# Key gathers of the first cache pair split from its values, keys turned ahead of queries, and rotation products kept in PSUM, in an eight-core attention block

**Profiler page.** One profiled execution on the slowest core, in us unless ns is written; L12 is line 12 of the kernel. 1 busy time (PEld: TensorE's weight loads), 2 busy tenths in 40 slices (PEclk: granted clock), 3 DMA queues, 4 the chain that ended last, 5 costly groups with the idle time before them and its releaser, 6 DMA issues.

```text
span 183.7 us, 3012 instructions; the slowest of 8 cores (179.6 to 183.7 us)
## 1 busy us (share of the span) xinstructions
PE 168.6 (92%) x990; PEld 147.8 (80%) x990; DVE 140.1 (76%) x317; ACT 125.4 (68%) x292; POOL 97.5 (53%) x102
## 2 busy tenths in 40 slices
PE   5979848949998899999999999999999999999993
PEld 5979748838896688888888988898889888878983
DVE  2272366498998989798889879987998499788942
ACT  2040226657699879788978898798968867889420
POOL 6604507552826880797179627432652346838860
PEclk9999999995799999999999999999999999999999
DMA  2997939999853693548345834463354313100001
GB/s 33 273 305 245 267 120 257 292 324 363 247 120 114 235 275 112 183 152 266 94 179 172 259 115 145 142 201 120 109 193 155 114 43 136 41 0 0 0 4 57
DMA packets 9023, 29.67 MB, mean 161 GB/s; under 512 B 1392, under 2 KB 1776, under 8 KB 9008
## 3 DMA queue, kind: packets, MB, share of 16 engines
q1 hardware_dynamic: 7056, 22.99, 39.3%
q0 software_dynamic: 1952, 6.49, 12.6%
HBM read 29.21 MB, written 0.26 MB: 160 GB/s over the span
## 4 chain that ended last, share of the span: by engine, by line
PE 45%; DVE 27%; DMA 9%; ACT 8%; issue 7%; POOL 2%; DVEq 0%; ACTq 0%
PE ps_a L1086 6%; PE ps_t L1094 5%; DVE wol L670 5%; PE ps_a L203 5%; DMA probs<-in_w,rows_at 4%; DVE ptl L670 4%; DVE probs L826 4%; PE ps_a L205 4%; PE ps_a L204 4%; DMA cache<-in_kv,rows_at 3%; ACT pth L468 3%; PE ps_o L203 3%; PE ps_o L205 3%; PE ps_o L204 3%; PE ps_s L203 3%
## 5 line engine op out<-in xcount | busy, mean ns | idle before, releaser
L516 ACT ACTIVATE probs<-probs,shift 128x640 f32<-128x640 f32 x32 | 26.8, 838 | 6.7 <-DVE shift L759 6.7
L759 DVE CUSTOM_DVE_ANT_0 probs<-ps_s,mask,rq 128x640 f32<-128x640 f32 x32 | 26.8, 875 | 1.7 <-PE ps_s L205 1.7
L670 DVE TENSOR_TENSOR ptl<-ps_t,pth 128x512 fp32r<-128x512 f32 x37 | 24.6, 686 | 3.3 <-ACT pth L468 3.2
L468 ACT ACTIVATE pth<-ps_t 128x512 fp32r<-128x512 f32 x37 | 21.4, 604 | 7.2 <-PE ps_t L1094 7.2
L314 POOL TENSOR_TENSOR wql<-ring,wqh 128x1024 fp32r<-128x1024 f32 x8 | 19.9, 2483 | 9.9 <-ACT wqh L468 9.9
L317 POOL DMA_INDIRECT cache<-in_kv,rows_at x16 | 18.5, 1154 | 10.9 <-PE ps_a L955 7.3
L314 POOL TENSOR_TENSOR wol<-ring,woh 128x1024 fp32r<-128x1024 f32 x7 | 17.2, 2458 | 9.7 <-ACT woh L468 9.6
L1094 PE MATMUL ps_t<-ident,probs 128*128 128x128 f32 x148 | 20.9, 273 | 0.8 <-DVE ptl L670 0.8
L203 PE MATMUL ps_s<-kth,qth 128*128 128x384 f32 (+1 forms) x64 | 21.0, 327 | 0.6 <-DVE qtl L670 0.5
L1094 PEld LDWEIGHTS ps_t<-ident,probs 128*128 128x128 f32 x148 | 17.8, 140 | 4.2 <-DVE ptl L670 1.2
L205 PE MATMUL ps_s<-kth,qtl 128*128 128x384 f32 (+1 forms) x64 | 20.6, 322 | 0.0
(11 more groups left out here) (188 smaller groups left out, 449.1 us busy)
## 6 DMA issues: line engine op xcount, KB each, us to landing
ring<-in_pieces SPq DMA_DIRECT2D x42, 512.0 KB, 4.7
x0t<-in_x_t SPq DMA_DIRECT2D x1, 256.0 KB, 4.6
cache<-in_kv,rows_at POOLq DMA_INDIRECT x16, 6.4
b_sb<-in_b SPq DMA_DIRECT2D x1, 256.0 KB, 3.7
out<-x1t SPq DMA_DIRECT2D x2, 128.0 KB, 1.8
qsin<-in_norm_w SPq DMA_DIRECT2D x1, 128.0 KB
probs<-in_w,rows_at POOLq DMA_INDIRECT x4, 8.5
tables<-in_inv_freq SPq DMA_DIRECT2D x1, 32.0 KB
```

Source lines behind the costliest of these rows:

```text
L468: return nc.scalar.activation(out_ap, in_ap, ACT.Copy).then_inc(s, 1)
L516: nc.scalar.activation(row, row, ACT.Exp, bias=shift[:, par, h:h + 1], scale=-1.0, accum_out=rows[:, par, h:h + 1]).then_inc(exp_done, 1)
L670: return nc.vector.tensor_tensor(out_ap, in_ap, hi_ap.bitcast(F32), ALU.subtract).then_inc(s, 1)
L759: last = nc.vector.tensor_tensor_reduce(probs[:, par, h, :], ps_s[:, at_s:at_s + KEYS], mask[:, :], rq[:, par, h:h + 1], 3.0e38, ALU.add, ...
```

**Starting point.**

| what | value |
|---|---|
| time, median of 3 (lowest to highest) | 186.76 us (186.35 to 187.3) |
| profiled execution: its own time, span of the slowest core | 185.61 us, 183.7 us |
| TensorE busy | 168.6 us (92%) |
| VectorE, ScalarE, GpSimd busy | 76%, 68%, 53% |
| granted TensorE clock, slice 41.3 to 45.9 us | 0.5 |
| granted TensorE clock, slice 45.9 to 50.5 us | 0.7 |
| granted TensorE clock, all other slices | 0.9 or more |
| 16 cache gathers, weight pieces through the ring | 16 x 256 KB, 42 x 512 KB |

**Reference program.**

```python
x = x + einsum('si,oi->so', x, w0[id0])
x = x + einsum('si,oi->so', x, w1[id1])
# attention: 32 query heads in 8 groups of 4, 8 key heads, head size 128
q, k, v = x @ Wq.T, x @ Wk.T, x @ Wv.T
q, k = rope(rmsnorm(q, q_norm_w), pos), rope(rmsnorm(k, k_norm_w), pos)   # pos = cache_len + arange(128)
k_all = concat([k_cache[block_table].reshape(512, 8, 128), k])            # 640 keys
v_all = concat([v_cache[block_table].reshape(512, 8, 128), v])
probs = softmax(where(valid, q @ k_all.T / sqrt(128), -1e30))
x = x + (probs @ v_all) @ Wo.T
x = x + x @ W3.T + b3 + 2 * (x @ A[id3].T) @ B[id3]
```

**Modification.** The first cache pair has tables of its own for keys and for values. Its four key gathers (1 KB a row) are asked for directly behind the two layers' weights, with no wait for the first layer; its value gathers are asked for in step 0, in two lots of two. The ring's loads from the fourth on wait for these keys alone. The keys of group 0 are turned on TensorE before the queries are made, and VectorE splits them first, then rotates the queries, then the key. ScalarE splits group 0's values at the end of step 0 and no longer early in it. GpSimd's split of a piece of group 2's query weights moves behind the first norm of group 1. The cosine product of the rotation stands in PSUM for all groups. Within every cache row the keys of both groups now stand ahead of the values.

```diff
@@ -160,7 +160,7 @@
         ld_x, ld_ids, ld_norm, ld_freq, ld_b3 = (sem(n) for n in ("ld_x", "ld_ids", "ld_norm", "ld_freq", "ld_b3"))
         ld_w0, ld_w1, ld_a, ld_b = [sem("ld_w0_0"), sem("ld_w0_1")], [sem("ld_w1_0"), sem("ld_w1_1")], sem("ld_a"), sem("ld_b")
         ld_ring = [sem(f"ld_ring{n}") for n in range(SLOTS)]
-        ld_kv = [sem(f"ld_kv{n}") for n in range(NGATHER)]
+        ld_kv, ld_first_keys = [sem(f"ld_kv{n}") for n in range(NGATHER)], sem("ld_first_keys")
         st_out = sem("st_out")
 
         const_set, id_made, key_made, ids_scaled, ids_made = (
@@ -219,10 +219,13 @@
 
         def cached(g, which):
 
-            lo = (g % PER_GATHER * 2 + which) * D
+            lo = (which * PER_GATHER + g % PER_GATHER) * D
             return cache[:, g // PER_GATHER, :, lo:lo + D]
 
-        def cache_in(eng, g):
+        def keys_in(eng, g):
+            eng.wait_ge(ld_first_keys if g < PER_GATHER else ld_kv[g // PER_GATHER], 16 * LC)
+
+        def values_in(eng, g):
             eng.wait_ge(ld_kv[g // PER_GATHER], 16 * LC)
 
         def wo_split(g, h):
@@ -296,10 +299,8 @@
                 load(i)
 
             piece_in(sp, "q", 0, 1)
-            load(3)
-
-            sp.wait_ge(ld_kv[0], 16 * LC)
-            for i in range(4, len(ORDER)):
+            sp.wait_ge(ld_first_keys, 16 * LC)
+            for i in range(3, len(ORDER)):
                 load(i)
             sp.wait_ge(mask_made, 1)
             sp.dma_start(b3_sb[:, :], b3.partition_broadcast(P)).then_inc(ld_b3, 16)
@@ -337,18 +338,23 @@
             for h in range(2):
                 gather(w1_sb[:, h * PIECE:(h + 1) * PIECE], w1[h], 1, ld_w1[h])
 
+            half_row = PER_GATHER * D
+            for c in range(LC):
+                gather(cache[:, 0, c, 0:half_row], kv[0][0], PAGES_AT + c, ld_first_keys)
+
+            def gather_first_values(cs):
+                for c in cs:
+                    gather(cache[:, 0, c, half_row:], kv[0][1], PAGES_AT + c, ld_kv[0])
+
             def gather_cache(n, c):
                 gather(cache[:, n, c, :], kv[n], PAGES_AT + c, ld_kv[n])
 
-            chunks = [(n, c) for n in range(NGATHER) for c in range(LC)]
+            chunks = [(n, c) for n in range(1, NGATHER) for c in range(LC)]
 
             def gather_caches(count):
 
                 for _ in range(count):
                     gather_cache(*chunks.pop(0))
-
-            pool.wait_ge(l0_done, KC)
-            gather_caches(LC)
 
             def wq_low(g, h):
                 pool.wait_ge(wq_hi, 2 * (g - PLAIN) + h + 1)
@@ -403,15 +409,19 @@
                 if n == -1:
                     key_norm()
                     query_norm(0, 0)
-                    gather_caches(LC)
+                    gather_caches(2)
                 elif n == 0:
+                    query_norm(0, 1)
+                    gather_caches(1)
                     key_norm()
-                    query_norm(0, 1)
+                    gather_caches(1)
+                    gather_first_values((0, 1))
+                    query_norm(1, 0)
                     wq_low(2, 1)
-                    query_norm(1, 0)
                     query_norm(1, 1)
+                    gather_first_values((2, 3))
+                    gather_caches(2)
                     values_low()
-                    gather_caches(2)
                 elif n == 1:
                     values_low()
                     key_norm()
@@ -505,7 +515,7 @@
                     high(kth[:, g % 2, 0:L], ps_t[0][:, :], kct_hi)
 
                 def values_high():
-                    cache_in(act, n)
+                    values_in(act, n)
                     if has(-2):
                         act.wait_ge(pv_done, n - 1)
                     high(vh[:, par, 0:LC, :], cached(n, 1), v_hi)
@@ -570,7 +580,6 @@
                 elif n == 0:
                     queries_high(0, 1)
                     keys_high(1)
-                    values_high()
                     key_squares()
                     for h in (0, 1):
                         exp(h)
@@ -585,6 +594,7 @@
                     new_value_high()
                     query_squares(1)
                     normalise()
+                    values_high()
                 else:
                     if n == 1:
                         queries_high(1, 1)
@@ -778,7 +788,7 @@
                     if has(0):
                         dve.wait_ge(qt_done, q_count(n))
                     q, rot, turned = by_head(q_bank(g, part)), qrot[:, at, :], qsin[:, at, :]
-                    q_cos = rot if g < EARLY else by_head(ps_o[:, :])
+                    q_cos = by_head(ps_o[:, q_heads(g, part)])
                     nc.vector.tensor_tensor(q_cos, q, table(0, 0, D, at), ALU.mult)
                     nc.vector.tensor_tensor(turned[:, :, 0:H2], q[:, :, H2:D], table(1, 0, H2, at), ALU.mult)
                     nc.vector.tensor_tensor(turned[:, :, H2:D], q[:, :, 0:H2], table(1, H2, H2, at), ALU.mult).then_inc(q_sin, 1)
@@ -841,9 +851,9 @@
                     nc.vector.tensor_tensor(acc[:, :], ps_o[:, :], acc[:, :], ALU.add).then_inc(y_added, 1)
 
                 if n == -1:
+                    keys_low()
+                    query_rotation(0)
                     key_rotation()
-                    query_rotation(0)
-                    keys_low()
                     queries_low(0)
                     new_key_low()
                     query_rotation(1)
@@ -1012,7 +1022,7 @@
 
                 def cached_keys(g):
 
-                    cache_in(pe, g)
+                    keys_in(pe, g)
 
                     if g > 2:
                         pe.wait_ge(pt_lo, NCH * (g - 2))
@@ -1052,8 +1062,6 @@
                             last = split_matmul(q_bank(n + 1, part), (x2th[:, cols(k)], x2tl[:, cols(k)]),
                                                 (wqh[:, nxt, k // 2, w], wql[:, nxt, k // 2, w]), k == 0, k == KC - 1)
                         last.then_inc(q_done, 1)
-                        if n == -1 and part == 0:
-                            cached_keys(0)
 
                 def queries_turn(g, part=0):
                     pe.wait_ge(q_rot, q_count(g, part))
@@ -1135,6 +1143,7 @@
 
                 if n == -1:
                     new_keys()
+                    cached_keys(0)
                     queries()
                     queries_turn(0)
                     new_key_turn()
...
-    cache = np.stack([np.asarray(L2_cond_k_cache), np.asarray(L2_cond_v_cache)], axis=3)
-    cache = cache.reshape(PAGES * PSIZE, NGATHER, PER_GATHER * 2 * D)
+    cache = np.stack([np.asarray(c).reshape(PAGES * PSIZE, NGATHER, PER_GATHER * D) for c in (L2_cond_k_cache, L2_cond_v_cache)], axis=2)
...
-        **{f"kv{n}": cache[:, n] for n in range(NGATHER)},
+        "first_keys": cache[:, 0, 0],
+        "first_values": cache[:, 0, 1],
+        **{f"kv{n}": cache[:, n].reshape(PAGES * PSIZE, 2 * PER_GATHER * D) for n in range(1, NGATHER)},
...
```

More of the change, by code:

```diff
@@ L1324 @@
     args += [[t[f"in_w{n}_{h}"] for h in range(2)] for n in range(2)] + [t["in_pieces"]]
-    args += [[t[f"in_kv{n}"] for n in range(NGATHER)]]
+    args += [[[t["in_first_keys"], t["in_first_values"]]] + [t[f"in_kv{n}"] for n in range(1, NGATHER)]]
     args += [t[f"in_{name}"] for name in ("norm_w", "inv_freq", "b3", "lora_a", "lora_b")]
```

**After the run.** Slower: a run takes 1.5% more time than it did.

| | before | after |
|---|---|---|
| time, median of 6 (lowest to highest) | 186.56 us (185.81 to 187.3) | 189.47 us (188.73 to 190.06) |
| ratio after/before, 95% interval | | 1.0154 (1.0119 to 1.019) |
| span of the profiled execution, slowest core | 183.7 us | 187.7 us |
| mean of the eight cores' spans, profiled execution | 181.9 us | 186.1 us |
| granted clock, mean by core, profiled execution | 0.981 to 1.0 | 0.963 to 0.980 |

The kernel became slower by 1.5%, 2.9 us: clear of the noise, though under 2%. In the two profiled executions each of the eight cores became longer, by 2.5 to 6.5 us. The profiled execution before took 185.61 us, 0.95 less than the median, and the one after 189.5, as its median; so the two traces lie 3.9 us apart by that time, and their mean spans 4.2 us.

What follows compares the result with a forecast made beforehand. The prediction took TensorE's data waits before the steady part, then ScalarE's wait for late first-pair values, as the limits. Its terms, -3 -2 +6.3 = +1.3 us, gave 188.0 us, range 184.0 to 190.5.

Steps and rivals of the forecast that it cites:

- the sign: Whole kernel: slower by 1.3 us, at 188.0 us; chances slower 0.50, same 0.19, faster 0.31.
- the first scores come about 3 us earlier: TensorE's start: its 3.01 us wait for the first cache pair goes, first scores near 26 instead of 29.05; -3 us.
- 2 us more from the rotation add: Group 1's last rotation add, before the turns: shortened from 2.47 us, it gains about 2 us more; -2 us.
- the sum: All terms together: -3 (first scores) -2 (rotation add) +6.3 (late values and clock) = +1.3 us.
- the 5 us that the prediction had in hand: Gain from first scores and rotation add before step 1, expected to be spent waiting for the first pair's values.
- the wait for the values: ScalarE, before step 1: values land at 48.5, first exponential near 50.6 instead of 49.80; 5 us gain spent, 0.8 lost.
- The clock: TensorE waits some 4 us for the query split, so its granted clock likely falls again, costing about 0.5 us more.
- The other side: Values land by 46, ScalarE never waits, 2 to 3 us of gain survive: 184.3 us; chance of faster 0.31.

**Why the prediction had the sign right and the size too small.**

**The main cause.** The change is 2.9 us slower because the last values of the first cache pair are asked for too late and ScalarE is made to wait for them ahead of unrelated work. Before, ScalarE split these values early in step 0, at 32.2 us on core 3, from a pair that had landed by 25.4. After, GpSimd reaches the last value gather at 47.4 us on core 3, behind a weight split and group 1's second norm, and it lands at 51.8; ScalarE stands 5.75 to 6.46 us on every core, and the query split, a weight split and step 1's first exponential stand behind it. That exponential came 4.05 us later in the mean of eight cores, and the spans grew by 4.2. Two edits of the changed kernel show that it is this wait. With all four value gathers asked for in one lot, ahead of GpSimd's weight split, four cores took 181.4 us in the mean, 1.3 ± 0.7 less than the kernel before beside it; the change had 4.2 more than the kernel before in the two profiles of its own comparison (186.1 against 181.9), which was not run beside these. With the gathers left late and only ScalarE's split moved behind the first exponentials, the four cores took 182.5 us against 182.7.

**Right: the first scores come about 3 us earlier.** The prediction had TensorE's wait of 3 us for the first keys vanish and put the first scores near 26 us. They came at 25.6 to 27.4 on seven cores, 2.75 us earlier in the mean. On core 3, whose rows it was worked out from, they came at 29.10 against 29.05, since its first two layers ended 3.3 us later than before: TensorE stood 1.20 us there with no visible cause, and had a granted clock of 0.81 from 13 to 22 us.

**Wrong: 2 us more from the rotation add.** The prediction had group 1's rotation add fall from 2.47 to 0.42 us, by the product in PSUM and the moved weight split, and TensorE's wait of 2.85 us behind it shrink by 2. The add did fall to 0.42 us. But the sum took this as won, and right behind the turns TensorE needs the second pair's keys. They were turned at 42.1 us in the mean of the cores before and at 40.4 after: of the 5 us that the prediction had in hand, 1.7 arrive there, and the rest is spent in a wait of 2.35 to 4.27 us for that landing, where six cores had waited 0.73 to 2.92 before. With the PSUM product alone on the kernel before, four cores gained 0.8 ± 0.8 us. The row needed for this was in the trace of before (core 3), which has the weight load ahead of those key turns in wait for the cache:

```profile
42.69 0.71 PEld L1024 LDWEIGHTS ps_t<-ident,cache 128*128 128x128 f32 x4 [0.53 <-DMA cache<-in_kv,rows_at]
```

In the new order the weight split does not stand beside these adds at all: with the one lot of value gathers and the product back in SBUF they took 0.42 us too.

**Right in kind, too small in size: the wait for the values.** The prediction named this wait of ScalarE for the first pair's values, the value split and the two splits behind it (2.1 us), TensorE's wait at the query split and the fall of the clock. It had the second norm of group 1 come 4 us earlier, at 41.5, and the last gather at 43.5. The first norm of group 1 did come 3.7 us earlier in the mean of the cores, but the second one only 1.9, and 1.4 on core 3, at 44.11. GpSimd's weight split of 2.36 us stood ahead of both norms before and stands between them now, from 41.42 to 43.78 on core 3: the prediction named it and did not count its time. What is left, 0.33 us on core 3 and 0.22 to 1.95 on the eight, is a wait for the norm's squares, which stand in ScalarE's list behind the split of the second pair's keys and so behind the landing just told. The last gather is the second one behind the norm, at 47.36. The landing took 4.45 us, close to the least seen before (4.0), so the flight was estimated well and the issue was not. Values expected at 48.5 came at 51.8 us, and the exponential expected at 50.6 at 53.57: a loss of 3.8 us there where 0.8 was put. In the terms of the sum, -3 -2 +6.3, the last was close: 1.7 us in hand at the second pair's keys and a lag of 4.05 at the exponential make 5.8 us in the means. Too large was the gain set against it, 5 us for 1.7. The late second pair alone does not explain the late gather: with that pair asked for early, GpSimd came to the second norm on core 3 at 44.97, straight behind its weight split, though the keys had been turned at 40.74 without a wait.

**The clock.** It fell where the prediction said: TensorE stood 5.32 us and then ran at a granted clock of 0.65 from 53.3 to 60 us on core 3. Before, the low stretch was 0.63 from 41.6 to 50.4 us, behind the wait at the rotation. One such stretch stands in each kernel, and step 1's scores, from 54.92 us, fall into it: they took 3.4 us, where they had taken 2.0 behind the low stretch of before (a 128x384 product took 0.52 us in place of 0.34). The experiments don't separate what it cost from the rest; the lag was 3.77 us at the exponential, at the start of this stretch, and 3.95 at its end, so that on core 3 it added about 0.2 us to the lag, where the prediction had put 0.5.

**The other side.** The way to a faster kernel that was named, values landing by 46 us, is what the one lot of gathers gave: landing at 45.9 on core 3. It gained 1.3 us and not the 2 to 3 us named. What holds it is likely the same landing of the second pair, for which TensorE waited 3.6 to 4.1 us there; no run had both the values and the second pair early, so that this is not shown.

**A rival that fell.** One could also hold that the second pair's keys, landing late, set the time of the change. With that pair asked for early, and the values as late as in the change, four cores took 187.0 us, 4.35 ± 0.65 more than the kernel before: no gain is seen, and ScalarE's wait for the values was 5.4 to 7.2 us. On two of these cores TensorE stood 2.49 us for VectorE's weight split instead, which took 3.42 us beside GpSimd's of 2.36.

**What to carry to other kernels.**

When a transfer is made later, look at which engine's list holds the wait for it and at everything that stands behind it there: the cost is that of the list, not of the transfer's user. When a gain moves work earlier, walk on to the next thing the same engine waits for, and only count what passes it; here an expected gain of 5 us met a landing that had moved by 1.7. A landing under a chain of gathers is dated from the last issue, and that issue from the engine that makes it, with each operation and each wait of its list: here a 2.36 us split that had moved in between.

**What the runs showed of the hardware.**

VectorE's add of two SBUF operands took 1.77 to 2.47 us beside GpSimd's split of a weight piece, on the six cores of the kernel before where they met, and ended 0.3 us behind that split's end; with one operand in PSUM, as the only edit of the kernel before, it took 0.42 us beside the same split, on all eight cores. By the Trainium skill, page "SBUF — State Buffer", sections "SBUF: two separate sides" and "Who interferes with whom", VectorE and GpSimd arbitrate for one port pair as an exclusive lock, which a VectorE operation with two SBUF inputs takes part in against GpSimd's reads; these rows agree.

It holds in both directions. With VectorE's weight split (both operands in SBUF) beside it, GpSimd's small norm add took 0.81 us at 44.11 on core 3 after the change, where the same add of the first norm took 0.19 us at 40.46; and that weight split took 3.42 us beside GpSimd's, where it took 1.22 us alone before.

On core 3 after the change a gather of 128 rows of 1 KB landed 4.45 us after its start, with the DMA engines 90% busy in that time (47.4 to 51.8 us), and one of 2 KB rows 7.01 us after its start, with them 97% busy (35 to 42 us). No run separates the size of the rows from the load.
